# Two relus of ScalarE in each long unit of a pair, none ahead of the copies in the short ones

### Which function is being tuned?

```python
# x[b]: 256 x 128, ctx[b]: 1601 x 128, dist[b]: 256 x 1601; 16 heads of 64, K = 32 hidden terms
for i in range(4):
    q = einsum('bfd,dnh->bfnh', norm(x), Wq[i]) * 64 ** -0.5
    k = einsum('btd,dnh->btnh', ctx, Wk[i]);  v = einsum('btd,dnh->btnh', ctx, Wv[i])
    hbias = relu(dist[..., None] @ Wth[i] + bth[i])          # 32 terms for every element of dist
    logits = einsum('btnh,bfnh->bnft', k, q) + mask + (hbias @ Wto[i] + bto[i])[..., 0]
    x = x + einsum('bfnh,nhd->bfd', einsum('bnft,btnh->bfnh', softmax(logits), v), Wo[i])
    x = x + relu(norm(x) @ Wf1[i] + bf1[i]) @ Wf2[i] + bf2[i]
```

### What does the change do?

A new function gives the terms that ScalarE makes in unit k of pair p. The long units make two, their own and that of the short unit behind them; the short units make none, except the first unit of a step; the last unit of a step makes its own alone. Buffers, waits and the number of relus are the same.

```diff
+            def relus_in(p, k):
+                u = 4 * p + k
+                if k % 2 == 1:
+                    return [u, u + 1] if u + 1 < UNITS else [u]
+                return [u] if u == 0 else []
...
                     if s < STEPS - 1:
-                        bias_relu((s + 1) * HID + u, k % 2, dist[:, (s + 1) % 2], slice(0, 1))
+                        for i in relus_in(p, k):
+                            bias_relu((s + 1) * HID + i, i % 2, dist[:, (s + 1) % 2], slice(0, 1))
                     if turns:
                         unit_copy(s, u, (0, 1), p, k)
```

### What did one profiled run look like?

How to read it: one execution, slowest core, us unless ns; L and a number is a source line. 1 busy time by engine, 2 the same in 40 slices (tenths; PEclk the granted TensorE clock), 3 DMA queues, 4 the chain that set the end, 5 groups by cost and what they waited for, 6 DMA issues and landing times. The chain is left out here.

```text
span 3738.0 us, 80918 instructions
## 1 busy us (share of the span) xinstructions
PE 3618.4 (97%) x32334; PEld 3362.3 (90%) x32334; DVE 3235.8 (87%) x5405; ACT 2842.7 (76%) x4496; POOL 1016.8 (27%) x1129
## 2 busy tenths in 40 slices
PE   5889999999999999999999999999999999999998
PEld 4779999999999999999999999999999999999975
DVE  6889899898898989989888989989889989987547
ACT  4668878788787878787787878878777877877543
POOL 1332222223222323322222222223222232221004
PEclk7789999999999999999999999999999999999999
DMA  7888878878777878888787887878777877874100
GB/s 184 170 165 170 153 146 167 152 153 161 155 150 158 158 152 161 154 157 158 155 151 154 159 153 154 163 152 160 155 151 155 162 153 153 156 131 96 40 14 6
DMA packets 236215, 541.67 MB, mean 145 GB/s; under 512 B 27841, under 2 KB 89793, under 8 KB 235841
## 3 DMA queue, kind: packets, MB, share of 16 engines
q0 software_dynamic: 151776, 432.06, 64.1%
q1 hardware_dynamic: 84064, 104.44, 9.3%
HBM read 99.15 MB, written 5.24 MB: 28 GB/s over the span
## 5 line engine op out<-in xcount | busy, mean ns | idle before, releaser
L448 POOL DMA_DIRECT2D sums<-relu x1024 | 906.7, 933 | 2367.3 <-DVE relu L1012 1558.7
L890 ACT ACTIVATE probT<-banks 128x512 f32<-128x512 f32 (+1 forms) x2048 | 938.5, 515 | 635.5 <-PE banks L494 635.0
L670 PE MATMUL banks<-ctxT,qk_sb 128*128 128x400 f32 (+1 forms) x6144 | 1250.3, 352 | 3.8 <-DVE nmA L1240 3.1
L670 PEld LDWEIGHTS banks<-ctxT,qk_sb 128*128 128x128 f32 x6144 | 1090.8, 189 | 8.3 <-DVE nmA L1240 4.1
L494 PE MATMUL banks<-ident,prob 128*128 128x128 f32 (+1 forms) x6848 | 959.2, 279 | 17.3 <-ACT probT L890 4.6
L1007 DVE SCALAR_TENSOR_TENSOR sums<-relu,slope,sums 128x1601 f32<-128x1601 f32 x497 | 933.2, 1878 | 0.0
L879 ACT ACTIVATE prob<-prob,nm 128x1601 f32<-128x1601 f32 x512 | 840.3, 1641 | 78.5 <-DVE nm L1240 75.7
L494 PEld LDWEIGHTS banks<-ident,prob 128*128 128x128 f32 (+1 forms) x6848 | 788.8, 142 | 117.2 <-issue 46.8
L1240 DVE CUSTOM_DVE_ANT_0 prob<-banks,sums 128x1200 f32<-128x1200 f32 x512 | 719.8, 1406 | 201.0 <-PE banks L670 113.5
L836 ACT ACTIVATE relu<-dist,neg_knot 128x1601 f32<-128x1601 f32 x512 | 840.8, 1643 | 42.7 <-DVE sums L1007 32.1
L705 PE MATMUL banks<-probT,value 128*64 128x128 f32 (+1 forms) x13312 | 783.6, 274 | 17.6 <-DVE xcur L1197 17.4
(11 more groups left out here) (158 smaller groups left out, 1980.9 us busy)
## 6 DMA issues: line engine op xcount, KB each, us to landing
sums<-relu POOLq DMA_DIRECT2D x512, 400.5 KB, 5.6
sums<-relu POOLq DMA_DIRECT2D x512, 400.0 KB, 4.2
dist<-in_fside SPq DMA_DIRECT2D x16, 1601.0 KB, 9.6
wpair<-products SPq DMA_DIRECT2D x128, 128.0 KB, 2.7
maskb<-in_mask SPq DMA_DIRECT2D x16, 800.5 KB, 6.3
ctxT_in<-in_ctxT SPq DMA_DIRECT2D x16, 800.5 KB, 6.0
wpair<-in_wv SPq DMA_DIRECT2D x128, 64.0 KB, 3.4
wo<-in_wo SPq DMA_DIRECT2D x256, 32.0 KB, 3.1
```

The costliest lines, as they stand in the source:

```text
L448: nc.gpsimd.dma_start(sums[:, parity, BY_DMA, lo:hi], buf[:, lo:hi], accum_op=ALU.add).then_inc(added[i], 16)
L670: last = mat(psum[:, 3 * c + i, 0:z - a], qk_sb[:, parity, qp, k % 2, (k // 2) * P:(k // 2 + 1) * P].bitcast(F32R), ctxT[:, s % 2, cp, a:z ...
L890: last = fun(probT[0:m, (u - 1) % 2, ts[0]:ts[-1] + 1, :], psum[0:m, 4 + g % 2, 0:len(ts) * P].rearrange("p (t q) -> p t q", q=P), ACT.Copy)
```

### How long did it take before?

| | before |
|---|---|
| median of 3 runs | 3739.9 us |
| the profiled execution's own time | 3739.84 us |
| its span | 3738.0 us |
| TensorE (PE) busy | 3618.4 us, 97% |
| VectorE (DVE) busy | 3235.8 us, 87% |
| ScalarE (ACT) busy | 2842.7 us, 76% |
| GpSimd (POOL) busy | 1016.8 us, 27% |
| relus of ScalarE (L836) | 512, 840.8 us, mean 1643 ns |
| ScalarE idle before the copies of the transposes (L890) | 635.5 us |
| mean granted TensorE clock | 0.981 |

### Faster or slower?

Change in run time: -0.63%.

The changed kernel takes 3716.1 us (median of 4 runs, 3715.3 to 3716.2), against 3739.9 us before in the same comparison: a ratio of 0.9937, with a 95% interval of 0.9919 to 0.9954. That is 23.8 us less. The number of instructions is the same on every engine. In the experiments, one execution of the kernel with only the relu of k = 0 moved took 5565.6 us at a granted clock of 0.648 and is left out of its ratio, and one of the filler kernel (3780.9 us at 0.934) is kept and widens its interval.

What follows compares the result with a forecast made beforehand. TensorE was taken to set the pace in all sixteen attention steps, ScalarE mattering only where TensorE waits for a copy. 75 x 0.34 = 26 us, less 2 us for VectorE: 3739.9 - 24 = 3716 us, range 3700 to 3736 us.

Steps and rivals of the forecast that it cites:

- The price of a wait: In a short unit where TensorE waits for ScalarE's copies, value matmuls to the end of the transposes: about 0.34 us lost.
- How many waits go away: Short units except each step's first: about five waits a step go, in fifteen steps, 75 x 0.34 = 26 us.
- Which units wait: Short units, taken as one kind: the relu ahead of the copies makes TensorE wait, 82 times in 2,900 us.
- Room in the long unit: ScalarE idles 1.97 us after the long unit's relu; a second relu of 1.53 us fits, 0.4 us to spare.
- The way to the slower side: Late exponential, second relu delays copies: 0.2 us in 120 second units undoes the gain; 3764 us if waits stay; slower, 0.06.
- What VectorE takes back: Near the norms, where TensorE already waits for VectorE, about 90% busy: 2 us of the gain is lost.
- The rival that the relus, being early, speed up VectorE: Filler experiment's rival: the gain came from relus being ready early for VectorE, so 3716 us; no chance given.

Runs made afterwards that it cites:

- the filler kernel: The changed kernel plus an extra unread ScalarE instruction of a relu's size ahead of the copies in k = 0 of every pair but a step's first: 3741.1 us.

### Why was the prediction right, and where it was loose?

**The outcome and its cause.** Forecast was 3716 us; measured is 3716.1 us, 23.8 us less than before. The main cause (a pair of heads has four units, k = 0 and 2 short, k = 1 and 3 long): in the first short unit of a pair (k = 0) ScalarE made a relu of 1.64 us ahead of the copies that empty the two transpose banks, and TensorE's third and fourth groups of transposes were done 0.34 us late. Without the relu there, the time from value product to value product through that unit fell from 12.70 to 12.36 us in five pairs of each step. Two runs show that it is this. With the relu of k = 0 alone moved the kernel took 3713.9 us against 3740.9 us before on that chip. With all relus moved but a filler of the same length ahead of the copies in k = 0 it took 3741.1 us, and the time through that unit was back at 12.71 to 12.72 us.

That forecast and measurement agree to 0.1 us is in part luck: pair 2 gave 0.12 us a step that was not counted, 1.9 us in all, and in the traces the first value product starts 1.2 us later than before.

**What bounds the kernel.** TensorE was named, and ScalarE only where TensorE waits for its copies. Right: the waits of that kind fell from 82 to 14 in the 2,900 us looked at, while ScalarE's idle time before its exponentials rose by 67 us (whole span) at no cost. The Trainium skill ("Perfetto Trace Analysis", section "Matmuls") says that independent groups should rotate through banks, so that emptying one overlaps the next group. The trace agrees only as far as the copy starts in time: with two banks in turn, a copy that started behind a relu still cost 0.34 us.

**The price of a wait.** 0.34 us was the forecast and is the measured difference (12.70 - 12.36 us). It was read from two short units of the kernel before, one that waited (1.13 us from the value matmuls to the next transposes, which took 0.81 us) and one that did not (0.89 and 0.71 us). Both are first short units, of pairs 4 and 3.

**How many waits go away.** Five a step was the forecast. Measured are five full ones (pairs 1 and 4 to 7) and a small one of 0.12 us in pair 2, where two more transposes ahead of the scores give ScalarE time; pair 3 has none, as a hidden-layer product stands there, and pair 0 keeps its relu and its wait. Together 1.82 us a step, where 5 x 0.34 makes 1.70 us.

**Which units wait.** This step missed, though the sum did not hang on it. The prediction spoke of the short units as one kind. In the 2,900 us looked at only the first of a pair waited, and the prediction had read no second one for its price. In the second the output product gives the copies 0.86 us more and the relu starts earlier. With the relu of k = 2 alone moved the kernel took 3740.4 us against 3740.9 us. Half of the change gains nothing. The sum escaped because it counted waits in the trace, and not short units; by units, 15 in each of 15 steps, 225 x 0.34 = 77 us would have been forecast.

**Room in the long unit.** A second relu was to fit, with 0.4 us to spare of the 1.97 us that ScalarE sat idle. That gap was read in a k = 1, which takes the relu of k = 2, the half that gains nothing. There 0.38 to 0.39 us is left in most pairs, as forecast. The relu of k = 0 goes to k = 3 of the pair before, which had 2.29 to 2.72 us and keeps 0.77 to 1.20 us. The way to the slower side, an exponential that starts late behind VectorE and a second relu that pushes the copies back, did come up: in k = 1 of pair 4 no idle time is left in any of the 13 steps read, and in one of them the copies started 0.24 us late. It cost nothing there: a product of TensorE stands between the second group of transposes and the third, and the time from value product to value product stayed at 12.98 us. With one more instruction of a relu's length in k = 1 it does cost: 3790.7 us, 75 us more than the changed kernel. The edge is real, and the useful half of the change stands well clear of it.

The two relus take 3.16 us, so the second costs 1.52 us and not the 1.64 us of its own duration. The Trainium skill ("ScalarE: Activation LUTs", section "What ACT_TABLE_LOAD costs") gives 280 ns + 0.833 ns per element for an activation with a pointer bias, and says that two back to back overlap by about 93 ns; at 1,601 elements that is an estimate of 1.61 us, and 1.52 us for the second. The trace agrees, with 1.63 to 1.64 us and 1.52 us.

**What VectorE takes back.** 2 us was forecast. Measured is 0.15 us a step, 2.2 us in 15 steps, all behind the end of the normalization in pair 1, where VectorE runs with no idle time but 0.17 us. TensorE is done with the first short unit 0.34 us sooner and then waits longer, ahead of the value product of k = 3, for VectorE to take the last output out of the bank: 0.46 us a step, was 0.29 us. In pair 1 the pitch from k = 1 to k = 3 rose from 13.00 to 13.16 us.

**The rival that the relus, being early, speed up VectorE.** From 400 to 3300 us the trace of before has no wait of VectorE on ScalarE's relu, and the kernel with the relus just as early but a filler in their old place in k = 0 took 3741.1 us. It has no part.

### What carries over to other kernels?

An engine at 76% with its work in the wrong order can hold up one at 97%: look at what stands ahead of the instruction that frees a bank, and move it to where the engine idles, if the gap there (1.97 us in the unit read) holds its start-to-start time (1.52 us). Read the gap in the very unit that takes it, and in all pairs: one pair's gap was used up to the last. Count the waits in the trace, not the places in the code: of two that look alike, one was worth 24 us and the other nothing.

### What did the runs show of the hardware?

Nothing came unexpected. Of use is that a filler activation of the same shape, whose output nobody reads, stood in for the relu exactly (1.65 us against 1.64 us, and 12.71 to 12.72 us against 12.70 us from value product to value product), so one can price a place in an engine's order without touching the data flow.
